# Attention plus a block-quantised FFN on eight cores: a third part of the FFN weights quantised inside the FFN, and output sums by accumulating DMAs

### Which function is being tuned?

```python
xn = layernorm(x)                       # x: (16, 2048, 1024) f32
out = x + attention(xn) + ffn(xn)

def attention(xn):                      # 16 heads of 64
    q, k, v = split(xn @ Wqkv + bqkv)
    # rows taken in the order of a mapping; every block of 64 queries sees 64 keys
    # (every 4th row) of its own 256-row segment
    s = softmax(q * 64**-0.5 @ Ksel.T)
    return (s @ Vsel) @ Wproj + bproj

def fq(x):                              # FP4 grid, blocks of 16 along the last dim
    scale = max(absmax(block) / 6, 1e-12)
    return nearest_on_grid(x / scale) * scale      # grid 0 .5 1 1.5 2 3 4 6, signed

def ffn(xn):                            # w_gate, w_up: (2816, 1024); w_down: (1024, 2816)
    h = silu(fq(xn) @ fq(w_gate).T) * (fq(xn) @ fq(w_up).T)
    return fq(h) @ fq(w_down).T
```

### What does the change do?

The 22 blocks of 128 hidden columns are divided 9 + 9 + 4 instead of 11 + 11. The first two parts (18 blocks) of all three weights are quantised during attention, in 60 chunks that end some steps before the last; the third part is quantised in 12 late chunks of 1024 columns inside the FFN, one in every three units. Until it is ready, the first 20 tiles (`NSHORT`) do two units each; their transposed x is kept in DRAM, and their third units are taken in later, among the units of tiles 20 to 31. There are 96 units and 52 groups of down products (`NG`). Attention results and x go straight into the output tensor: x by an accumulating DMA, and each group's down product by ScalarE copies from PSUM and another accumulating DMA, where VectorE added them before. In late groups ScalarE does these copies first in its step, half by half. The down product lags its unit by four instead of three, and the eight w_down turns are issued as 2 + 5 + 1 at earlier points.

```diff
-HU = FI // 2
-HB = HU // 128
+PB = [9, 9, 4]
+OFFB = [0, 9, 18]
+HU = 128 * PB[0]
 NB = HU // 16
-
+FD = 128 * OFFB[2]
+UCH = [[(0, 384), (384, 384), (768, 384)], [(0, 384), (384, 384), (768, 384)], [(0, 512)]]
...
-    for _c0, _cw in ((0, 1024), (1024, 1024), (2048, 768)):
+    for _c0, _cw in ((0, 768), (768, 768), (1536, 768)):
         CHUNKS.append(("d", _r, _c0, _cw))
-for _r in range(NIC):
+for _r in range(OFFB[2]):
     CHUNKS.append(("g", _r, 0, 1024))
     CHUNKS.append(("u", _r, 0, 1024))
 NCH = len(CHUNKS)
 NWD = 3 * NKC
 NPRO = 11
-CHUNK_END = [min(NCH, NPRO + ((j + 1) * (NCH - NPRO) + 30) // (NTT - 1)) for j in range(NTT)]
+CHUNK_END = [min(NCH, NPRO + ((j + 1) * (NCH - NPRO) + 27) // (NTT - 4)) for j in range(NTT)]
+
+
+LATE = [(k, r) for r in range(OFFB[2], NIC) for k in ("g", "u")] + [("d", r) for r in range(0, NKC, 2)]
+NLATE = len(LATE)
+LATE_AT = [2 + 3 * c for c in range(NLATE)]
+
+
+NSHORT = 20
+
+
+def unit_order():
+
+    units, n, held = [], 0, list(range(NSHORT))
+    for t in range(NTT):
+        units += [(t, p, n, False) for p in range(2 if t < NSHORT else 3)]
+        n += 1
+        if t >= NSHORT:
+            left = NTT - t
+            for _ in range((len(held) + left - 1) // left):
+                units.append((held.pop(0), 2, n, True))
+                n += 1
+    return units
+
+
+UNITS = unit_order()
+NU = len(UNITS)
+NG = UNITS[-1][2] + 1
+FIRST_OF = [next(i for i, e in enumerate(UNITS) if e[0] == t) for t in range(NTT)]
+LAST_OF = [max(i for i, e in enumerate(UNITS) if e[0] == t and not e[3]) for t in range(NTT)]
+G_START = [next(i for i, e in enumerate(UNITS) if e[2] == n) for n in range(NG)]
+G_LAST = [max(i for i, e in enumerate(UNITS) if e[2] == n) for n in range(NG)]
+G_TILE = [UNITS[i][0] for i in G_LAST]
+G_HELD = [UNITS[i][3] for i in G_LAST]
+COL = [sum(len(UCH[e[1]]) for e in UNITS[:i]) for i in range(NU + 1)]
+HELD_AT = [i for i, e in enumerate(UNITS) if e[3]]
+LAG = 4
...
-    partial_dram = nc.dram_tensor("partial_dram", [NSEQ * SEQ, D], F32, kind="Internal").ap()
-    wdq_dram = nc.dram_tensor("wdq_dram", [D, FI], BF16, kind="Internal").ap()
+    wdq_dram = nc.dram_tensor("wdq_dram", [D, FD], BF16, kind="Internal").ap()
+    xq_dram = nc.dram_tensor("xq_dram", [NSHORT * 128, D], BF16, kind="Internal").ap()
...
+                def turn_wd(r0, r1):
+                    for r in range(r0, r1):
+                        wd_tr.inc(sync.dma_start_transpose(
+                            out=wdT[:, :, 128 * r:128 * (r + 1)],
+                            in_=wdq_dram[128 * r:128 * (r + 1), :]), 16)
...
+                    if t == 0:
+                        sync.wait_ge(w_tr[0].h, moved(NWD - 2))
+                        sync.wait_ge(w_tr[1].h, moved(NWD - 1))
+                        sync.wait_ge(pv_pe.h, NTT)
+                        turn_wd(0, 2)
+                turn_wd(2, 7)
                 sync.wait_ge(w_tr[0].h, moved(NCH - 2))
                 sync.wait_ge(w_tr[1].h, moved(NCH - 1))
-                for r in range(2):
-                    pld[r].inc(sync.dma_start(out=pp[r][:], in_=partial_dram[128 * r:128 * (r + 1), :]), 16)
...
-                        r = (s - 5) // 2
-                        if 0 <= r < NTT:
-                            sync.wait_ge(resid.h, 2 * (r + 1))
-                            ost[r % 2].inc(sync.dma_start(out=out[128 * r:128 * (r + 1), :], in_=pp[r % 2][:]), 16)
-                    else:
-                        r = (s - 6) // 2 + 2
-                        if 2 <= r < NTT:
-                            sync.wait_ge(ost[r % 2].h, 16 * (r // 2))
-                            pld[r % 2].inc(sync.dma_start(out=pp[r % 2][:],
-                                                          in_=partial_dram[128 * r:128 * (r + 1), :]), 16)
...
+                        p = UNITS[u][1]
                         sync.wait_ge(h_out.h, u + 1)
-                        if u >= 3:
...
+                        if u >= 4:
+                            sync.wait_ge(down_u.h, 2 * (u - 3))
+                        hqt[u % 4].inc(sync.dma_start_transpose(
+                            out=hqT[u % 4][:, 0:PB[p], :], in_=hc[u % 2][:, 0:128 * PB[p]].bitcast(BF16)), 16)
...
+                    if s == 2:
+                        turn_wd(7, NKC)
+                    for c in range(NLATE):
+                        kind, r = LATE[c]
+                        if c >= 1 and s == LATE_AT[c] - 1:
+                            late_load(c)
+                        if s == LATE_AT[c] + 3:
+                            if c == 0:
+                                sync.wait_ge(fill_ev.h, len(FILL))
+                                sync.wait_ge(p_st[0].h, 16 * (NTT // 2))
+                                sync.wait_ge(p_st[1].h, 16 * (NTT // 2))
+                            sync.wait_ge(l_out.h, c + 1)
...
+                    for t in range(NSHORT):
+                        if s == FIRST_OF[t] + 1:
+                            sync.wait_ge(xqt[t % 2].h, 16 * (t // 2 + 1))
+                            xq_st[t % 2].inc(sync.dma_start(out=xq_dram[128 * t:128 * (t + 1), :],
+                                                            in_=xqT[t % 2][:].rearrange("p k c -> p (k c)")), 16)
+                    for i, u in enumerate(HELD_AT):
+                        if s == u - 2:
+                            t = UNITS[u][0]
+                            sync.wait_ge(xq_st[t % 2].h, 16 * (t // 2 + 1))
+                            if i < 2:
+                                sync.wait_ge(l_k.h, NLATE)
+                            else:
+                                sync.wait_ge(up_done.h, COL[HELD_AT[i - 2] + 1])
+                            xqh[i % 2].inc(sync.dma_start(out=xqH[i % 2][:].rearrange("p k c -> p (k c)"),
+                                                          in_=xq_dram[128 * t:128 * (t + 1), :]), 16)
...
+                for s in range(0, NU + LAG + 3):
+                    for n in range(NG):
+                        if s == G_LAST[n] + LAG + 2:
+                            t = G_TILE[n]
+                            pool.wait_ge(down_ev.h, 2 * (n + 1))
+                            if n >= 2:
+                                pool.wait_ge(o_add[n % 2].h, 16 * (n // 2))
+                            pool.wait_ge(x_add[t % 2].h, 16 * (t // 2 + 1))
+                            if G_HELD[n]:
+                                pool.wait_ge(o_add[t % 2].h, 16 * (t // 2 + 1))
+                            o_add[n % 2].inc(pool.dma_start(out=out[128 * t:128 * (t + 1), :], in_=pp[n % 2][:],
+                                                            accum_op=ALU.add), 16)
+                    for t in range(2, NTT):
+                        if s == FIRST_OF[t - 2]:
                             x_scale(t)
-                    r = s // 2
-                    if s % 2 == 1:
-                        pool.wait_ge(pld[r % 2].h, 16 * (r // 2 + 1))
-                        padd[r % 2].inc(pool.dma_start(out=pp[r % 2][:], in_=xin[128 * r:128 * (r + 1), :],
-                                                       accum_op=ALU.add), 16)
+                    for t in range(NTT):
+                        if s == FIRST_OF[t] + 2:
+                            pool.wait_ge(p_st[t % 2].h, 16 * (t // 2 + 1))
+                            if t >= 2:
+                                pool.wait_ge(x_add[t % 2].h, 16 * (t // 2))
+                            x_add[t % 2].inc(pool.dma_start(out=out[128 * t:128 * (t + 1), :],
+                                                            in_=xin[128 * t:128 * (t + 1), :],
+                                                            accum_op=ALU.add, max_dma_last_dim=4096), 16)
...
-                for s in range(NU + 3):
+                for s in range(NU + LAG):
                     if s < NU:
-                        t, half = s // 2, s % 2
-                        if half == 0:
-                            pe.wait_ge(xqt[t % 2].h, 16 * (t // 2 + 1))
+                        t, p, n, held = UNITS[s]
+                        if held:
+                            i = HELD_AT.index(s)
+                            pe.wait_ge(xqh[i % 2].h, 16 * (i // 2 + 1))
+                            xq = xqH[i % 2]
+                        else:
+                            xq = xqT[t % 2]
+                            if p == 0:
+                                pe.wait_ge(xqt[t % 2].h, 16 * (t // 2 + 1))
...
+                        if s == LAST_OF[NSHORT]:
+                            pe.wait_ge(l_tr.h, 16 * late_trs[NLATE])
+                        for c, (i0, iw) in enumerate(UCH[p]):
+                            g = COL[s] + c
...
-                        r, half = u // 2, u % 2
-                        pe.wait_ge(hqt[u % 3].h, 16 * (u // 3 + 1))
-                        if half == 0 and r >= 1:
-                            pe.wait_ge(resid.h, 2 * r)
+                        t, p, n, held = UNITS[u]
+                        pe.wait_ge(hqt[u % 4].h, 16 * (u // 4 + 1))
```

(203 more changed lines are left out.)

93 lines of the change are left out of this document (45 added, 48 removed).

### Where does the old version spend its time?

The page is one execution under the profiler, slowest core; times in us unless marked ns, Lnnn a source line. Parts: engine busy times, 40 slices in busy tenths (PEclk is TensorE's granted clock), DMA queues, the critical chain, the costliest instruction groups (busy, mean ns, idle before and its releaser), DMA issues.

```text
span 1534.2 us, 26956 instructions; the slowest of 8 cores (1523.5 to 1534.2 us)
## 1 busy us (share of the span) xinstructions
PE 1336.5 (87%) x9169; PEld 701.5 (46%) x9169; DVE 1177.8 (77%) x1505; ACT 862.8 (56%) x1114; POOL 387.1 (25%) x421
## 2 busy tenths in 40 slices
PE   1652798887788768699999999999999999999997
PEld 0322455555555534344444444444444444444443
DVE  4537887999999995488877877777777777778755
ACT  3534777777777755355455455555555555555542
POOL 5324444555555330011111111121111111111100
PEclk9966899999999989899999999999999999999999
DMA  8969467979999865935454444464454453454433
GB/s 204 215 172 227 155 213 208 236 221 206 224 226 237 213 155 135 193 90 138 94 111 119 102 106 116 104 109 111 104 112 108 105 120 99 108 119 98 99 82 97
DMA packets 251582, 225.96 MB, mean 147 GB/s; under 512 B 202932, under 2 KB 206644, under 8 KB 251192
## 3 DMA queue, kind: packets, MB, share of 16 engines
q1 hardware_dynamic: 222880, 140.02, 38.4%
q0 software_dynamic: 20640, 63.06, 19.5%
q10 hardware_dynamic: 7928, 21.17, 4.0%
HBM read 139.76 MB, written 44.08 MB: 120 GB/s over the span
## 4 chain that ended last, share of the span: by engine, by line
PE 64%; issue 10%; ACT 8%; DMA 8%; DVE 5%; SPq 2%; POOL 1%; ACTq 1%; DVEq 0%; POOLq 0%
PE acc L839 19%; PE psPV L820 19%; PE psS L811 14%; PE psT L811 5%; DMA Wv_sb<-Wqkv 3%; PE acc L686 2%; SPq L435 2%; ACT wki L850 2%; PE acc L672 2%; DMA xgk<-xin,xidx 1%; PE acc L740 1%; ACT po L935 1%; DVE atk L1183 1%; PE acc L659 1%; ACT wc L854 1%
## 5 line engine op out<-in xcount | busy, mean ns | idle before, releaser
L820 PE MATMUL psPV<-wuT,xqT 128*128 128x512 bf16 (+1 forms) x1536 | 335.6, 361 | 0.0
L839 PE MATMUL acc<-wdT,hqT 128*128 128x512 bf16 x1408 | 317.3, 382 | 17.0 <-DMA hqT<-hc 15.3
L811 PE MATMUL psS<-wgT,xqT 128*128 128x512 bf16 x1024 | 241.9, 379 | 0.0
L820 PEld LDWEIGHTS psPV<-wuT,xqT 128*128 128x128 bf16 x1536 | 150.3, 98 | 153.9
L839 PEld LDWEIGHTS acc<-wdT,hqT 128*128 128x128 bf16 x1408 | 138.3, 98 | 179.6 <-issue 22.4
L617 POOL DMA_DIRECT2D pp<-xin x32 | 35.1, 1098 | 629.8 <-DMA pp<-partial_dram 629.6
L1082 ACT COPY su<-psPV 128x512 f32<-128x512 f32 (+1 forms) x192 | 106.0, 552 | 151.0 <-PE psPV L820 148.3
L686 PE MATMUL acc<-xnT,Wq_sb 128*128 128x256 bf16 x1024 | 133.9, 296 | 53.3 <-ACT po L935 50.6
L811 PEld LDWEIGHTS psS<-wgT,xqT 128*128 128x128 bf16 x1024 | 100.1, 98 | 120.3
L686 PEld LDWEIGHTS acc<-xnT,Wq_sb 128*128 128x128 bf16 x1024 | 106.9, 106 | 86.2 <-issue 66.8
L1060 ACT ACTIVATE hki<-sg 128x1408 int16<-128x1408 f32 x64 | 87.7, 1371 | 93.6 <-DVE sg L1367 93.6
(11 more groups left out here) (107 smaller groups left out, 1991.8 us busy)
## 6 DMA issues: line engine op xcount, KB each, us to landing
partial_dram<-po ACTq DMA_DIRECT2D x32, 512.0 KB, 5.8
xb<-xin SPq DMA_DIRECT2D x32, 512.0 KB, 4.1
pp<-partial_dram SPq DMA_DIRECT2D x32, 512.0 KB, 3.8
pp<-xin POOLq DMA_DIRECT2D x32, 512.0 KB, 5.7
out<-pp SPq DMA_DIRECT2D x32, 512.0 KB, 2.6
wrow<-wg SPq DMA_DIRECT2D x22, 512.0 KB
wrow<-wu SPq DMA_DIRECT2D x22, 512.0 KB
wrow<-wd SPq DMA_DIRECT2D x16, 512.0 KB
```

The source lines that it names most:

```text
L811: m = pe.matmul(psG[g % 3][:, 0:iw], xqT[t % 2][:, k, :], wgT[half][:, k, i0:i0 + iw], start=(k == 0), stop=(k == NKC - 1))
L820: m = pe.matmul(psV[g % 3][:, 0:iw], xqT[t % 2][:, k, :], wuT[half][:, k, i0:i0 + iw], start=(k == 0), stop=(k == NKC - 1))
L839: m = pe.matmul(psD[oc], hqT[u % 3][:, k, :], wdT[:, HB * half + k, 512 * oc:512 * (oc + 1)], start=(half == 0 and k == 0), stop=(half == ...
```

### What were the times without the change?

| what | before |
|---|---|
| time, median of 3 runs | 1544.61 us (1538.99 to 1553.59) |
| profiled execution, its time | 1535.84 us |
| its span (slowest core; all cores 1523.5 to 1534.2) | 1534.2 us |
| TensorE (PE) busy | 1336.5 us, 87% |
| weight loads (PEld) busy | 701.5 us, 46% |
| VectorE (DVE) busy | 1177.8 us, 77% |
| ScalarE (ACT) busy | 862.8 us, 56% |
| GpSimd (POOL) busy | 387.1 us, 25% |
| DMA | 225.96 MB, mean 147 GB/s |

### What was predicted before the run?

VectorE and DMA were taken to set the pace in attention, TensorE in the FFN from 700 to 900 us. Sum: 1544.6 - 25 - 13 + 8 + 4 = 1518.6 us; predicted 1518, range 1490 to 1548.

### Did it help?

New time over old: 1.0115, so slower.

| what | before | after |
|---|---|---|
| time, median (4 runs each) | 1541.8 us | 1558.18 us (1556.06 to 1559.83) |
| ratio, with its 95% interval | | 1.0115 (1.0079 to 1.0151) |
| span of the slowest core | 1534.2 us | 1555.9 us |
| TensorE busy | 1336.5 us | 1346.7 us |
| VectorE busy | 1177.8 us | 1169.5 us |

A forecast was written before the change was run, and what follows sets the result against it.

The forecast's parts named there:

- the 4 us that the sum allowed: Whole kernel: a cost of 4 us for the smaller units, the accumulating stores and the longer tail.
- The other terms: Attention gains 25 us, the start of the FFN gains 13, VectorE in the first 20 tiles costs 8.
- The other side I named: First 20 tiles: VectorE, awaiting ScalarE, paces 40 units, 1.6 us more each, 64 us; 1570 us; slower by over 1% 0.10.
- The estimate of 91% for VectorE: First 20 tiles and late chunks: shrunken unit passes, unshrunk x passes and chunks keep VectorE some 91% busy before waits.
- the 8 us allowed for it: First 20 tiles and late chunks: a cost of 8 us for VectorE being some 91% busy before waits.
- 25 us for taking 12 chunks out of the attention steps: Attention: less VectorE quantising gains 25 us, since not all of the time taken out returns.
- the estimated 54 us of VectorE work: Attention: 12 chunks of 1024 weight columns leave, at an estimated 4.5 us of VectorE quantising each, 54 us in all.
- 13 us from earlier and shorter w_down turns: Start of the FFN: turns as two plus five plus one and a lag of four units remove most waiting, 13 us.
- a longer tail within the 4 us: End of the kernel: a longer tail, sharing a 4 us cost with smaller units and accumulating stores.

### Why was the prediction wrong?

I forecast 1518 us, 1.7% less than before, and the change came out at 1558.2, 1.15% slower (ratio 1.0115, 1.0079 to 1.0151).

**The main cause.** In the late tiles, where the third units of the first 20 tiles are made up for, TensorE waits 29.2 us in seven stalls for the x of the second held unit of a tile (a held unit is such a third unit, its x read back from DRAM), and runs its next matmuls at about half the rate (3.57 us for eight of 512 columns, against 1.73). With nothing changed but that this load is issued before the hidden block's transpose in SyncE's step, those waits vanish and the kernel takes 1518.2 us in place of 1558.2, which is 1.2% faster than the kernel before (ratio 0.9879, 0.9844 to 0.9914). The 40 us lie in the stretch with the stalls: from the first gate product to the last up product the median core takes 953.4 us in the change and 912.6 with the load moved. The load stood in SyncE's queue behind a transpose that waits for VectorE, whose block was late because ScalarE's copies of the down sums, put first in its step, wait for the down product. Putting those copies last removes the stalls as well, but TensorE then waits 13.0 us for the sums and the time is 1534.1. Both edits together give 1535.4, so copies first cost only through the load behind the transpose. One part is not taken apart: in the seven stalls the load took 5.8 to 7.0 us, and 2.8 just before the first of them. Why it was slow there no run shows; issued sooner, it no longer matters.

The Trainium skill's page "DMA: Bandwidth & Descriptors", section "Anatomy of one DMA — SWDGE (gpsimd) path", notes that "any semaphore wait happens on the issuing sequencer before dispatch". This case agrees: SyncE's wait for the hidden block ended at 1110.24 us, and the load, whose own waits took 0.02 us each, went out only behind that block's transpose, at 1111.76 us.

**The step that failed.** The term that failed is the 4 us that the sum allowed for smaller units, accumulating stores and the tail together: the late load alone cost 40. For the late tiles I had compared TensorE's columns, which are the same as before, and nothing else. I did not follow what each short unit needs and from whom. The held unit's x is loaded two units ahead. Two full units would be 23.4 us of TensorE; the two short ones here are 10.4 (six times eight matmuls at 1.73 us), and the load's issue was tied to another unit's quantising. In the first stall it went out 2.6 us before TensorE ran out of work and took 7.0 us to land.

**That 1518.2 us is the number of the forecast is partly chance.** I forecast a gain of 26 us, 1.7%, on 1544.6; with the load moved the gain is 1.2%, and the kernel before took 1538.6 us beside that run. The other terms, below, came out smaller than forecast, gains and costs alike, and partly cancel.

**The other side I named was the wrong place.** I named VectorE in the first 20 tiles, at 1.6 us a unit, as the strongest way to a slower kernel. From 700 to 900 us TensorE was busy for 200 of 200 us and VectorE for 183.07. The estimate of 91% for VectorE was right, and it held nothing up there; the 8 us allowed for it were not spent in that stretch.

**Attention: nearly right.** I counted 25 us for taking 12 chunks out of the attention steps. The FFN's first matmul starts at 568.2 us instead of 592.8 on the slowest cores, and over all eight cores the median start moves from 590.1 to 568.2, 22 us; with the load moved alone, which leaves attention as it is, it is 572.5, 18 us. From 450 to 550 us VectorE is busy 82.94 us, before 96.04. So a third to somewhat under half of the estimated 54 us of VectorE work that left came back as time.

**The start of the FFN: not shown as a gain.** I expected 13 us from earlier and shorter w_down turns. Before, every core waited for the first hidden block at one point (12.4 us on the slowest). After, six of the eight cores have no stall of that kind, but the slowest one waits 11.5 us for the third tile's x behind the turns, and the time is that of the slowest core. With the load moved, the stretch from the first gate product to the last up product takes 912.6 us in the median core, before 909.5, so no net gain shows there, although some 6 us of it are down products that the tail no longer has to do. Issuing the first two stores of x between the turns changed nothing (1558.9 us). Whether a core falls into this wait differs between runs of the same code at that place, and why is not settled.

**The tail: shorter, not longer.** I had allowed for a longer tail within the 4 us. After the last gate and up products the slowest core takes 26.9 us instead of 30.0. At the undisturbed rate the five down products left there are 12.9 us, the four before 19.0. TensorE idles 13.4 us there instead of 9.0, which takes back part of the saving; no run tried it alone.

### What carries over to other kernels?

When a change makes units shorter, count every prefetch lead again in the new unit's time. Then look in the issuing queue at what stands ahead of the prefetch: a load whose data is long ready belongs before the first entry that waits for another engine, with a lead that covers the slowest load seen, not the usual one. And an engine's order of work (copies first or last) can't be judged by itself: here the same order was some 24 us worse or some 15 us better, depending on what was queued behind its result.

### What did the runs show of the hardware?

A short stall cost more than its length. After 4.6 us without work TensorE's next eight matmuls of 512 columns took 3.57 us instead of 1.73, at a granted clock of 0.50, the lower of its two levels, and the eight after them 2.28; before the stall and from 1124.84 us on the clock was 1.00. Over the seven stalls the sixteen matmuls behind each took 13.7 us more than undisturbed ones would. With the waits of 29.2 us that is 42.9; from the first gate product to the last up product the slowest core took 43.3 us less with the load moved (917.5 against 960.8). The Trainium skill's page "TensorE: Matmul & The Clock Gate", section "What's actually happening", names two clocks, 1.2 and 2.4 GHz. The trace agrees: the first eight matmuls after the stall run at 446 ns each (3.57 us / 8) and undisturbed ones at 216, a little over twice.

The accumulating stores into the output in DRAM, 52 of 512 KB with a median of 7.3 us to landing, held up nothing in the short tiles: from 650 to 1060 us TensorE on the slowest core was busy for 410 of 410 us. In the first stall they shared the DMA engines with the late load: from 1111.70 to 1118.80 us their queue took 64% of the engines' time and the queue of the load 31%. How much of the load's 7.0 us comes from that no run shows.
